# Stage 1 of a gated convolution kernel: moments and coefficients on VectorE, traces on GpSimd, the last sum by accumulating transfers

**Profile.** One profiled execution on the slowest core, in us unless ns is written; L12 is line 12 of the kernel. 1 busy time (PEld: TensorE's weight loads), 2 busy tenths in 40 slices (PEclk: granted clock), 3 DMA queues, 4 the chain that ended last, 5 costly groups with the idle time before them and its releaser, 6 DMA issues. The chain is left out here.

```text
span 9296.1 us, 116170 instructions
## 1 busy us (share of the span) xinstructions
PE 7567.1 (81%) x27150; PEld 4438.2 (48%) x27150; DVE 7560.4 (81%) x13295; ACT 6090.9 (66%) x12788; POOL 4078.9 (44%) x6789
## 2 busy tenths in 40 slices
PE   6777787777787777887787877777877787999998
PEld 3444444444444444444444444444444444888887
DVE  6888888888888888888888888888888886666665
ACT  5766676666676666676666676666666665555554
POOL 4555555555555555555555555555555552000000
PEclk8998999999999999999999999999999998999999
DMA  1111111111111111111111111111111111888887
GB/s 37 33 39 39 38 34 38 33 39 38 39 34 38 34 38 38 39 34 38 34 38 39 39 34 37 35 38 39 39 34 34 38 38 46 189 204 200 202 198 169
DMA packets 901432, 562.74 MB, mean 61 GB/s; under 512 B 68176, under 2 KB 884304, under 8 KB 884304
## 3 DMA queue, kind: packets, MB, share of 16 engines
q1 hardware_dynamic: 900688, 554.81, 22.1%
HBM read 284.13 MB, written 270.53 MB: 60 GB/s over the span
## 5 line engine op out<-in xcount | busy, mean ns | idle before, releaser
L266 PE MATMUL ps_add<-prod_a,ident 128*128 128x512 f32 x3072 | 1698.1, 636 | 5.7 <-DVE inp_vec L710 5.7
L324 PE MATMUL ps_gate<-gate_w,xn_t 128*128 128x384 f32 x4096 | 1462.8, 501 | 107.6 <-ACT soft L498 107.6
L410 POOL TENSOR_TENSOR forget_prod<-forget 128x1024 f32<-128x1024 f32 x128 | 648.0, 5063 | 1889.5 <-ACT soft L498 1889.5
L338 PE MATMUL ps_turn<-ident,xn 128*128 128x128 f32 x2048 | 409.0, 335 | 1135.1 <-ACT xn L530 1120.4
L266 PE MATMUL ps_add<-prod_b,ident 128*128 128x512 f32 x2048 | 1135.5, 638 | 0.0
L324 PEld LDWEIGHTS ps_gate<-gate_w,xn_t 128*128 128x128 f32 x4096 | 772.6, 196 | 709.4 <-issue 308.3
L530 ACT ACTIVATE xn<-x_row,nmr_x,rstd_x 128x128 f32<-128x128 f32 x2048 | 831.4, 484 | 415.3 <-POOL nmr_x L402 415.3
L338 PEld LDWEIGHTS ps_turn<-ident,xn 128*128 128x128 f32 x2048 | 305.5, 174 | 1503.8 <-ACT xn L530 1291.0
L710 DVE TENSOR_TENSOR inp_vec<-ps_add,in_gate 128x512 f32<-128x512 f32 x512 | 340.7, 686 | 766.9 <-PE ps_add L266 766.9
L266 PEld LDWEIGHTS ps_add<-prod_a,ident 128*128 128x128 f32 x3072 | 597.1, 207 | 559.3 <-issue 537.2
L312 PE MATMUL ps_gram<-ln_x 128*128 128x129 f32 x4096 | 560.8, 293 | 329.4 <-ACT ln_x L537 329.4
(11 more groups left out here) (172 smaller groups left out, 17830.0 us busy)
## 6 DMA issues: line engine op xcount, KB each, us to landing
x_block<-x_dram SPq DMA_DIRECT2D x264, 512.0 KB, 5.8
x_row<-in_x_dram SPq DMA_DIRECT2D x256, 512.0 KB, 5.5
x_dram<-x_row SPq DMA_DIRECT2D x128, 1024.0 KB, 3.9
out_dram<-out_half SPq DMA_DIRECT2D x1024, 128.0 KB, 3.1
dft_row<-in_dft_dram SPq DMA_DIRECT2D x128, 64.0 KB, 6.0
norm_block<-norm_dram SPq DMA_DIRECT2D x132, 16.0 KB, 3.8
norm_dram<-rstd_x SPq DMA_DIRECT2D x128, 8.0 KB, 1.4
norm_dram<-nmr_x SPq DMA_DIRECT2D x128, 8.0 KB, 1.4
```

The costliest lines, as they stand in the source:

```text
L266: last = nc.tensor.matmul(psA[bank][:, :, :], ident[:, :], four(t, g), start=t is terms[0], stop=t is terms[-1])
L324: last = nc.tensor.matmul(psG[:, b, 0:3 * C], XNT[:, 4 * g + b, :], wg[:, :], start=True, stop=True)
L338: last = nc.tensor.transpose(psT[:, b, :], XN[:, 4 * g + b, :], ident[:, :])
L410: return TT(dst[:, :, :], FG[:, :, 0:H], FG[:, :, H:C], op)
```

**Old kernel.**

- profiled execution's own time: 9,297.92 us
- span of its profile: 9,296.1 us
- granted TensorE clock, mean: 0.922 of full speed
- busy: TensorE / VectorE / ScalarE / GpSimd: 81% / 81% / 66% / 44%
- GpSimd goes quiet (end of stage 1): in slice 34 of 40 of 232 us each
- VectorE in stage 1: 8 tenths of every slice but the first
- one row in stage 1 (start of matrix_part at 3018.55 us to the next row's at 3078.18 us): 59.63 us
- xn starts after b_straight of the row (3023.09 us to 3043.73 us): 20.64 us

**Reference program.**

```python
forget_gate = sigmoid(xn @ Wf + bf + 2.0); input_gate = sigmoid(xn @ Wi + bi)
delta = softplus(xn @ Wd + bd) * 0.1          # xn = layer norm of x over channels
mag = sqrt(Ar**2 + Ai**2 + 1e-08); scale = 0.95 * sigmoid(mag) / (mag + 1e-08)
Ar, Ai = Ar * scale, Ai * scale
inp_r = delta_r * input_gate_r * (Br * x_r - Bi * x_i)
inp_i = delta_i * input_gate_i * (Br * x_i + Bi * x_r)
for _ in range(16):                            # h starts at 0
    h_r, h_i = fg_r * (Ar*h_r - Ai*h_i) + inp_r, fg_i * (Ar*h_i + Ai*h_r) + inp_i
x = x + concatenate([h_r, h_i])                # x1
# second layer: tokens of x1, layer norm, W, batch norm, y = sigmoid(Wx_t + y @ V.T), x1 + ys
```

**Patch.** Moments of both layer norms go from GpSimd to VectorE as fused operations, with only the root left to GpSimd (a power of -0.5, where ScalarE took a logarithm and an exponential and GpSimd a Newton step). The coefficients of the next row go to VectorE too, spread between the steps of the chain. trace1 and det1 go to GpSimd. x1 is no longer summed on TensorE and copied by ScalarE: GpSimd issues four transfers of 512 KB a row that add the matrix part and then the scalar part to x in SBUF. The gates are done in units of 128 columns through four PSUM banks, the input gate has one buffer instead of two, and the order of the row changes on every engine. Below, the new lines of each engine; lines taken out are those of the kernel above that have no counterpart.

```diff
 # TensorE
-                    if has_last(r):
-                        for g in range(4):
...
-                            add_up(g % 2, g, x_of(m, -1), PAS[(m + 1) % 2], VV).then_inc(x1_sums, 1)
+                    def gates(first, end):
...
+                        for u in range(first, end):
+                            g, k = divmod(u, 3)
+                            pe.wait_ge(xnt_ready, NGRP * (r + 1) + g + 1)
+                            if from_row(r, 0) or u >= 4:
+                                pe.wait_ge(gate_read, UNITS * (r + 1) + u - 3)
+                            for b in range(4):
+                                last = nc.tensor.matmul(psG[:, u % 4, b * C:(b + 1) * C], XNT[:, 4 * g + b, :], wg[:, k * C:(k + 1) * C],
+                                                        start=True, stop=True)
+                            last.then_inc(gate_sums, 1)
...
+                    gates(0, 3)
                     if has_chain(r):
                         ah(0)
                         ah(1)
+                    gates(3, 4)
+                    if has_chain(r):
                         ah(2)
+                    if has_last(r):
+                        add_gram(0)
+                    if has_chain(r):
                         ah(3)
...
                     if has_last(r):
                         add_gram(1)
+                    gates(4, UNITS)
                     if has_chain(r):
                         n1()
 # GpSimd: the whole row
+                    if has_last(r):
+                        x_last = x_of(m, -1)
+                        for h in range(2):
+                            pool.wait_ge(chain, chain_at(r - 1, "matrix_part", h))
...
+                            nc.gpsimd.dma_start(x_last[:, h * HB:(h + 1) * HB, :], PAS[(m + 1) % 2][:, h * HB:(h + 1) * HB, :],
+                                                accum_op=ALU.add).then_inc(part_added[h], 16)
+                    if has_last(r):
+                        for h in range(2):
+                            pool.wait_ge(chain, chain_at(r - 1, "scalar_part", h))
+                            pool.wait_ge(part_added[h], 16 * r)
...
+                            nc.gpsimd.dma_start(x_last[:, h * HB:(h + 1) * HB, :], VV[:, h * HB:(h + 1) * HB, :],
+                                                accum_op=ALU.add).then_inc(x1_ready[h], 16)
+                    if has_chain(r):
+                        pool.wait_ge(gate_read, UNITS * (r + 1))
+                        pool.wait_ge(chain, chain_at(r, "b_cross", 1))
...
+                        TT(FPROD[:, :, :], FG[:, :, 0:H], FG[:, :, H:C], ALU.mult).then_inc(forget_prod, 1)
+                        TT(FSUM[:, :, :], FG[:, :, 0:H], FG[:, :, H:C], ALU.add).then_inc(forget_sum, 1)
+                    if has_next(r):
+                        pool.wait_ge(var1_ready, r + 2)
+                        TT(rstd1[:, :], moment[0][5][:, :], minus_half[:, :], ALU.pow).then_inc(root1_ready, 1)
+                    if has_chain(r):
...
+                        TT(TR1[:, :, :], FSUM[:, :, :], cf(0), ALU.mult).then_inc(traces, 1)
...
+                        TT(DT1[:, :, :], FPROD[:, :, :], cf(3), ALU.mult).then_inc(traces, 1)
+                    if has_last(r):
+                        pool.wait_ge(var2_ready, r)
...
+                        TT(rstd2[:, :], moment[1][5][:, :], minus_half[:, :], ALU.pow).then_inc(root2_ready, 1)
 # ScalarE: order of the row
-                            nc.scalar.activation(four(x_of(m, -1), g), psA[g % 2][:, :, :], ACT.Identity).then_inc(x1_copied, 1)
-                        inverse_root(vsum, log_var, guess, var1_ready, r + 2, log1_done, guess1_ready)
+                    between()
+                    mag_root()
...
                         lnx(0)
-                    gates(1)
+                    if has_chain(r):
+                        square("trace2_sq", TR4, TR2, "trace2")
+                        square("det4", DT4, DT2, "trace2")
+                        square("trace2_half_sq", HS2, TR2, "trace2", 0.5)
                     if has_last(r):
                         lnx(HB)
-                    gates(2)
+                    if has_chain(r):
+                        square("trace4_half_sq", HS4, TR4, "trace4", 0.5)
+                    gates(0, 9)
...
+                    gates(9, UNITS)
 # VectorE: after b_straight, b_cross and the statistics of the next row
+                    def norm_sums(i, stats, done, base):
+                        dif, sq, mean, _, _, _ = moment[i]
+                        TT(dif[:, :], stats[:, :, 1], stats[:, :, 4], S).then_inc(done, 1)
+                        TT(sq[:, :], stats[:, :, 2], stats[:, :, 5], A).then_inc(done, 1)
+                        TT(mean[:, :], stats[:, :, 1], stats[:, :, 4], A).then_inc(done, 1)
...
+                        STT(mag2[:, :], msq[:, 0:H], SPECTRAL_EPS, msq[:, H:2 * H], A, A).then_inc(mag2_ready, 1)
...
+                        norm_sums(0, stats1, norm1_step, base1)
+                        norm_parts(0, norm1_step, base1, LN1_EPS)
+                        norm_var(0, norm1_step, base1, var1_ready)
...
+                        at("gain", lambda h: STT(full(IG, h), full(SP, h), 0.1, full(IG, h), M, M), [0], needs="softplus")
...
+                        norm_shift(0, rstd1, nmr1, norm1_step, base1, root1_ready, r + 2, norm1_ready)
...
+                        stats_last(0)
                     if has_chain(r):
                         at("inp", inp, [0, 1], needs="gain", sums=bx_sums)
...
+                        stats_last(1)
+                    if has_chain(r):
+                        at("inp", inp, [2, 3], needs="gain", sums=bx_sums)
...
+                        at("trace2", lambda h: STT(pair(TR2, h), pair(DT1, h), -2.0, pair(TR2, h), M, A), square="det2")
+                    if has_last(r):
+                        norm_shift(1, rstd2, nmr2, norm2_step, base2, root2_ready, r, norm2_ready)
+                    if has_chain(r):
+                        at("fah", fah, [0, 1], sums=ah_sums)
+                        at("trace4", lambda h: STT(pair(TR4, h), pair(DT2, h), -2.0, pair(TR4, h), M, A), square="trace2_sq")
...
+                    at("matrix_part", lambda h: TT(full(PA, h), full(PA, h), both(HS2, h), M), needs="b1")
+                    at("scalar_part", lambda h: TT(full(VV, h), full(VV, h), both(AC, h), M), square="scalar_coef")
```

More of the change, by code:

```diff
@@ L90, in metaformer @@
             FGS = [sb(f"forget{i}", [P, NB, C]) for i in range(2)]
-            IGS = [sb(f"in_gate{i}", [P, NB, C]) for i in range(2)]
+            IG = sb("in_gate", [P, NB, C])
             SP = sb("soft", [P, NB, C])
@@ L103, in metaformer @@
             stats2 = sb("stats_x1", [P, NB, 6])
[L104 to L107, removed]
+            moment = [[sb(f"{n}{i}", [P, NB]) for n in ("mean_dif", "square_sum", "mean_sum", "dif_sq", "var_half", "var")] for i in (1, 2)]
+            rstd1, nmr1, rstd2, nmr2 = [sb(n, [P, NB]) for n in ("rstd_x", "nmr_x", "rstd_x1", "nmr_x1")]
             E = sb("dft_row", [P, P])
@@ L111, in metaformer @@
             msq = sb("mag_sq", [P, 2 * H])
[L112 to L115, removed]
+            mag, mag2, log_mag2, mag_guess, guess_sq, mag_newton, inv_mag, mag_inv_mag, inv_mag_eps, scale, sig = [
+                sb(n, [P, H]) for n in ("mag", "mag2", "log_mag2", "mag_guess", "guess_sq", "mag_newton", "inv_mag", "mag_inv_mag",
+                                        "inv_mag_eps", "scale", "mag_sig")]
+            minus_half = sb("minus_half", [P, NB])
             coef = [sb(f"coef{i}", [P, 7, H]) for i in range(2)]
@@ L157, in metaformer @@
             n_sums = sem("n_sums")
-            x1_sums = sem("x1_sums")
-            x1_copied = sem("x1_copied")
+            part_added = [sem(f"matrix_part_added{h}") for h in range(2)]
+            x1_ready = [sem(f"x1_ready{h}") for h in range(2)]
+            pool_step = sem("pool_step")
             lnx_ready = sem("lnx_ready")
@@ L484, in square, with gates @@
                         for h in range(2):
-                            act.wait_ge(chain, chain_at(r, after, h))
+                            if after in ("trace1", "det1"):
+                                act.wait_ge(traces, 2 * r + (1 if after == "trace1" else 2))
+                            else:
+                                act.wait_ge(chain, chain_at(r, after, h))
                             nc.scalar.activation(halves(dst, h), halves(src, h), ACT.Square, bias=bias).then_inc(squares, 1)
-                    def gates(g):
+                    def gates(first, end):
@@ L507, in mag_root @@
-                    def mag_root():
-                        if has_next(r):
-                            inverse_root(mag2, log_mag2, mag_guess, mag2_ready, r + 2, log_mag_done, mag_guess_ready)
+                        for u in range(first, end):
+                            g, k = divmod(u, 3)
+                            act.wait_ge(gate_sums, UNITS * (r + 1) + u + 1)
```

(117 more changed lines are left out.)

209 lines of the change are left out of this document (58 added, 151 removed).

**Effect.** New time over old: 1.0107, so slower.

The changed kernel takes 9,395.8 us (median of three runs, 9,392.02 to 9,396.24) against 9,295.95 us before: ratio 1.0107, interval 1.0084 to 1.013. The forecast was 9,065 us, so it is slower where a gain was forecast. Stage 2's first load is issued at 7,913.0 us instead of 7,835.5 us: of the 94 us between the two profiled spans, 77.5 lie in stage 1 (0.6 us a row) and 17 behind it.

A forecast was written before the change was run, and what follows sets the result against it. VectorE was taken to bound stage 1, which bounds the time; terms a row of -5.5 - 1 - 2.5 + 3.5 + 3 + 0.7 = -1.8 us, times 128 = -230 us, gave 9,065 us, range 8,780 to 9,420.

The forecast's parts named there:

- the term for GpSimd's company: VectorE's row in stage 1: GpSimd's four large products beside VectorE may cost a further 0.7 us a row.
- wait for the first sums of TensorE (inp): VectorE's 6.0 us a row in stage 1: xn comes 6 to 7 us earlier, so 5.5 us go.
- wait for the second sums (fah): VectorE's second wait for TensorE in stage 1, 2.1 us a row: 1 us of it goes.
- both traces: VectorE's row in stage 1: it loses both traces, 2 x 1.23 = 2.5 us a row.
- 25 small operations: VectorE's row: eleven near 64x64 size cost 2 us, fourteen of 16 elements 1.5 us with waits, 3.5 in the sum.
- waits for ScalarE's squares: VectorE at trace4 and b4: eight normalisations on ScalarE come ahead of the square of trace2; 3 us a row put.
- The slow end that the forecast named: GpSimd's accumulating transfers take twice a load, 11 us; x1 some 5 us late for VectorE's statistics; time about 9,650 us.

**Why the prediction was wrong.**

The forecast was 1.8 us a row less (9,065 us); stage 1 took 0.6 us a row more. The measured 9,395.8 us lies within the stated range of 8,780 to 9,420, near its slow end, but it moved the other way.

**The main cause.** Two operations of VectorE on 128x64 tiles for the next row's coefficients, mag2 (the squared magnitude) and inv_mag (its inverse root), take 3.32 and 2.02 us instead of 0.22. GpSimd is in the midst of a 128x1024 product when VectorE comes to them, and VectorE, which sets the pace of stage 1, stands until GpSimd is done. In a row of the changed kernel mag2 ends at 3050.78 us and GpSimd's sum of the forget halves at 3050.68; inv_mag ends at 3061.69 and GpSimd's det1 at 3061.60. In the very first row, with GpSimd idle, mag2 takes 0.21 us. Moved ahead of the row statistics it takes 0.23 us (0.42 in the mean), and the first 16-element difference behind them takes 2.58 us in its place. Leaving GpSimd's sum out shortened mag2 by 2.25 us and the row by 2.5 us (9,093 us, ratio 0.9765); issuing the second transfers behind GpSimd's products shortened both by 1.5 us (ratio 0.9899). The hold on mag2 alone, 3.1 us a row, is some 400 us in 128 rows, against an outcome 100 us slower.

The Trainium skill states the rule on the page SBUF — State Buffer, section "Who interferes with whom": a VectorE instruction with two SBUF inputs contends with a GpSimd instruction that reads SBUF, one with at most one SBUF input (outside VectorE's 2-port modes) does not, and the ports that they share are an exclusive lock for which the order of issue decides who blocks. In part the traces here agree: the statistics (16 in 3.18 us) and inp (0.68 us, one input in PSUM) keep their length beside the same products that hold mag2 and inv_mag. They also differ. mag2 begins before GpSimd's sum and is still held to the end of it; in one row it begins 0.1 us ahead of the product and takes 5.15 us. And beside GpSimd's power the softplus sums, with two SBUF inputs, keep their 1.23 us.

**The step that failed** is the term for GpSimd's company, forecast at 0.7 us a row and measured at 4.9 us (3.32 + 2.02 - 2 x 0.22). It was sized as a slowing, from a softplus sum of 1.78 instead of 1.23 us; it is a standstill whose length is what is left of GpSimd's work, however small VectorE's own is. Many small operations among few large ones of the other engine are therefore a costly case, and that is what the change made. The trace of the kernel before held the sign of it: single softplus sums took from 1.20 to 2.91 us, which the mean of 1.78 hides, and GpSimd's product, which ran beside VectorE's b_straight and b_cross, took twice its sum of the same shape. GpSimd before, 0 to 7700 us (busy us, mean ns, idle before):

```profile
L410 POOL TENSOR_TENSOR forget_prod<-forget 128x1024 f32<-128x1024 f32 x127 | 642.4, 5058 | 1875.0 <-ACT soft L498 1875.0
L410 POOL TENSOR_TENSOR forget_sum<-forget 128x1024 f32<-128x1024 f32 x127 | 299.2, 2356 | 42.3 <-DVE prod_b L694 42.3
```

**Net is not gross.** Of the 4.9 us the 1.8 us on inv_mag cost nothing here: with inv_mag moved out of det1's way it took 0.22 us, the wait for TensorE's sums grew from 1.7 to 3.4 us, and the time did not fall (ratio 1.0115, against 1.0107). So what the holds cost net is about the 3.1 us on mag2.

**The other terms** in us a row, forecast and measured:

| | forecast | measured |
|---|---|---|
| wait for the first sums of TensorE (inp) | -5.5 | -4.3 |
| wait for the second sums (fah) | -1 | -2.1 |
| both traces | -2.5 | -2.5 |
| 25 small operations without the holds, by their starts | +3.5 | about +3.0 |
| waits for ScalarE's squares (2.7 and 0.7, one of 0.3 gone) | +3 | +3.1 |
| operations of the kernel before that are no longer slowed (softplus, b_cross, k2, dk2) | none | -1.9 |
| wait for GpSimd's power, twice a row | none | +1.0 |
| waits before softplus and b_straight that the kernel before had | none | -0.4 |
| GpSimd's products | +0.7 | about +4.9 |

The measured terms add up to +0.8 us a row, stage 1 grew by 0.6. The 1.9 us from operations no longer slowed stood in no term of the forecast; that they softened the miss was luck. The new wait behind eight normalisations on ScalarE was foreseen rightly; with the squares put first it went and the kernel took 9,049.7 us (ratio 0.972). The slow end that the forecast named, accumulating transfers that take twice a load and bring x1 some 5 us late, did not come about: they land in 5.4 and 4.9 us, a load in 5.3. (5 us a row on top of the forecast would be about 9,700 us, not the 9,650 stated.)

**The first wait.** Its root was named rightly, GpSimd's moments that hold back xn, but xn starts 15.8 us behind the start of b_straight (3040.05 to 3055.81 us) instead of 20.6, so 4.9 us earlier and not 6 to 7. The hold on mag2 lies ahead of xn: with GpSimd's sum left out xn starts 13.7 us behind b_straight. The wait also fell short in part because TensorE runs its sums at half speed. Without the sum of x1 it idles 7.7 us at the start of the row and 6.4 us before the turning. The view by stretches for one row after (PE, PEld, DVE, ACT, POOL busy, then granted clock, DMA share, GB/s):

```profile
3036.00:3039.00 3.00, 0.87 (x3) 0.19 (x1) 3.00 (x4) 2.61 (x6) 1.48 (x2) 1.00 0.12 25
3039.00:3042.00 3.00, 0.00 (x0) 0.00 (x0) 3.00 (x2) 2.99 (x3) 0.29 (x1) 0.69 1.05 197
3042.00:3045.00 3.00, 0.41 (x1) 0.41 (x2) 3.00 (x5) 2.68 (x6) 0.86 (x1) 0.50 1.02 193
...
3057.00:3060.00 3.00, 1.93 (x5) 1.21 (x6) 3.00 (x11) 3.00 (x9) 3.00 (x2) 0.50 0.00 0
3060.00:3063.00 3.00, 3.00 (x6) 1.15 (x5) 3.00 (x9) 1.02 (x3) 1.60 (x1) 0.50 0.00 0
```

At 0.5, its 1.2 GHz level, a pair of 512-column sums takes 2.1 us; at full clock 1.0. So work taken off an engine that was not the limit cost time: with idle products on TensorE up to the turning the kernel took 9,287 us (ratio 0.9991), 0.8 us a row less; with the sum of x1 back on TensorE 9,002 us, 3.1 us a row less, about half of it through GpSimd's order (1.5 us when the transfers alone were moved) and the rest with a wait for the sums that is 1.3 us shorter. That keeping TensorE busy gains time is shown; how much of the rest is the clock and how much the order of TensorE's work stays open in this kernel. With the holds removed the two came out alike: idle products alone gained 1.7 us a row (ratio 0.9484 to 0.9246), the sum back on TensorE 1.8 (0.9234, mag2 then standing a little later). The 17 us behind stage 1 stay open too: 1,477 us there after, 1,461 before, 1,464 with the sum back on TensorE.

**What the change was worth.** Its parts gain once the holds are gone: with GpSimd's products beside VectorE's one-operand work, det1 back on VectorE and the squares first it took 8,812.53 us (ratio 0.9484), and with the sum of x1 on TensorE as well 8,584.18 us (0.9234).

**What to carry to other kernels.**

Before work is moved to GpSimd, list for each of its instructions what VectorE does meanwhile: here operations with two SBUF operands stood until its 128x1024 products and sums ended, though not beside its power, so place such products beside statistics or reads of PSUM. A stall shows as a small operation whose mean is many times that of its shape; search the rows for those first. And price a cut on an idle engine by what its gap does to its clock and to the order of its neighbours.

**What was not expected of the hardware.**

GpSimd's power on 128x16 takes 2.92 us with VectorE waiting for it (the last row and the first) and 3.87 us in an ordinary row, beside VectorE's softplus sums, which keep their 1.23 us; an addition of that tile took 0.22 us in the kernel before (the median; 0.37 to 0.47 in the mean). An accumulating transfer of 512 KB inside SBUF lands in 5.4 or 4.9 us (matrix part, scalar part), much as a load from memory does (5.3 us). mag2, begun during GpSimd's product, stays held through the sum right behind it, while in one early row inv_mag was let go between trace1 and det1 (1.32 us); why the two differ is not shown.
